# Graph attention on one core: exponentials in SBUF, rounds of three tiles, sums read by ScalarE and scaled by GpSimd

### What is the reference?

```python
att = jnp.exp(jnp.einsum('ehd,ehd->eh', Q[receivers], K[senders]) / sqrt(DK))
denom = jax.ops.segment_sum(att, receivers, num_segments=N)
att = att / denom[receivers]
msg = att[:, :, None] * V[senders]
agg = jnp.zeros((N, HEADS, DV), dtype=V.dtype).at[receivers].add(msg)
out = jax.nn.relu(agg).reshape(N, HEADS * DV)
out = jax.nn.relu(out @ Wa + ba)
```

### What was edited?

The exponentials no longer go back into PSUM but into a new SBUF tile es with four buffers; VectorE reads them from there, and att has five buffers in place of three. The scores wait for the exponential of tile n-3 and no longer for its multiply. TensorE issues the scores of three tiles and then the sums of three tiles. VectorE keeps the transposes and the inversion of the denominators (five steps, from the fifth to the ninth multiply of a set). The sums themselves are read by ScalarE (Relu, PSUM to the SBUF tile numS, two a set), and GpSimd multiplies them by the inverted denominators into aggT, two products of 32 x 416 a set, followed by a drain.

```diff
--- before.py
+++ after.py
@@ -39,6 +39,7 @@
 THIRDS = [(0, 416), (416, 416), (832, 418)]
 WIDE = 448
 SETS = HEADS // 2 * len(THIRDS)
+EB, AB, GP = 4, 5, 3
 TINY = 1.2e-38
 
 
@@ -269,7 +270,9 @@
         aggT = ph("aggT", [128, 2, NQ], F32, 70)
         Kst = ph("Kst", [128, 4, N], F32R, 0)
         Qst = ph("Qst", [128, 4, N + 2], F32R, 96)
-        att = ph("att", [P, 3, 2, 420], F32, 116)
+        att = ph("att", [P, AB, 2, 420], F32, 134)
+        es = ph("es", [P, EB, 2, 420], F32, 150.5)
+        numS = ph("numS", [128, 2, WIDE], F32, 116)
         sumsT = ph("sumsT", [128, WIDE], F32, 125.875)
         rden = ph("rden", [128, WIDE], F32, 127.625)
         dens = ph("dens", [128, WIDE // 32], F32, 133.5)
@@ -389,7 +392,7 @@
         oh_made, c_sum, c_read = sem("oh_made"), sem("c_sum"), sem("c_read")
         levels_made, cx_made = sem("levels_made"), sem("cx_made")
         s_made, s_exp, att_made, att_used = sem("s_made"), sem("s_exp"), sem("att_made"), sem("att_used")
-        head_kept = sem("head_kept")
+        head_kept, num_kept, den_read, den_made = sem("head_kept"), sem("num_kept"), sem("den_read"), sem("den_made")
         st_used = sem("st_used")
         wr_scaled, hT_scaled, hT_scaled2 = sem("wr_scaled"), sem("hT_scaled"), sem("hT_scaled2")
         z_made, z_out = sem("z_made"), sem("z_out")
@@ -556,6 +559,16 @@
                 w, m = i // 2, i % 2
                 gp.dma_start(qk_d[w, 0, 128 * m:128 * m + 128, :], qk_hi[:, i % 2, :].bitcast(F32)).then_inc(qk_out[i], 16)
                 gp.dma_start(qk_d[w, 1, 128 * m:128 * m + 128, :], qk_lo[:, i % 2, :].bitcast(F32)).then_inc(qk_out[i], 16)
+
+            for i in range(SETS):
+                o, w = THIRDS[i % 3]
+                gp.wait_ge(num_kept, 2 * i + 2)
+                gp.wait_ge(den_made, i + 1)
+                for j in range(2):
+                    h = 2 * (i // 3) + j
+                    nc.gpsimd.tensor_tensor(aggT[32 * (h % 4):32 * (h % 4) + 32, h // 4, o:o + w],
+                                            numS[32 * j + 32:32 * j + 64, i % 2, 0:w], rden[32 * j + 32:32 * j + 64, 0:w], ALU.mult)
+                gp.drain().then_inc(head_kept, 1)
 
             z_v = z_d.rearrange("(t p) d -> t p d", p=P)
 
@@ -889,7 +902,7 @@
             V_.memset(ps[:, 6 * 512:].rearrange("p (b n) -> p b n", b=2)[:, :, THIRDS[2][1]:WIDE], 1.0)
             v.drain()
 
-            def keep_heads(i, step):
+            def invert(i, step):
 
 
                 pair, (o, w) = i // 3, THIRDS[i % 3]
@@ -898,39 +911,34 @@
                     if step == 0:
                         v.wait_ge(att_used, T * i + T)
                     c = slice(224 * step, (224, w32)[step])
-                    V_.transpose(sumsT[:, c], sums_of(i, 0, 128, w32)[:, c])
+                    k = V_.transpose(sumsT[:, c], sums_of(i, 0, 128, w32)[:, c])
+                    if step == 1:
+                        k.then_inc(den_read, 1)
                 elif step == 2:
                     v.drain()
                     V_.tensor_scalar(dens[:, 0:w32 // 32], sumsT[:, 0:w32:32], TINY, None, ALU.add)
                     v.drain()
                     V_.reciprocal(dens[:, 0:w32 // 32], dens[:, 0:w32 // 32])
-                elif step < 5:
+                else:
                     if step == 3:
                         v.drain()
+                        at_least(v, head_kept, i)
                     c = slice(7 * (step - 3), (7, w32 // 32)[step - 3])
-                    V_.transpose(rden[:, 32 * c.start:32 * c.stop].rearrange("p (b q) -> p b q", q=32),
-                                 dens[:, c].unsqueeze(2).to_broadcast([128, c.stop - c.start, 32]))
-                else:
-                    if step == 5:
-                        v.drain()
-                    j, half = divmod(step - 5, 2)
-                    h = 2 * pair + j
-                    c = slice(208 * half, (208, w)[half])
-                    k = V_.scalar_tensor_tensor(aggT[32 * (h % 4):32 * (h % 4) + 32, h // 4, o + c.start:o + c.stop],
-                                                sums_of(i, 96 * j, 32, w)[:, c], 0.0, rden[32 * j + 32:32 * j + 64, c], ALU.max, ALU.mult)
-                    if step == 8:
-                        k.then_inc(head_kept, 1)
+                    k = V_.transpose(rden[:, 32 * c.start:32 * c.stop].rearrange("p (b q) -> p b q", q=32),
+                                     dens[:, c].unsqueeze(2).to_broadcast([128, c.stop - c.start, 32]))
+                    if step == 4:
+                        k.then_inc(den_made, 1)
 
             for n in range(SETS * T):
                 i, s, pair, o, w = set_of(n)
                 v.wait_ge(s_exp, n + 1)
-                if n >= 3:
-                    v.wait_ge(att_used, n - 2)
-                V_.tensor_tensor(att[:, n % 3, :, 0:w], scores_of(n, w), C[:, s, o:o + w].unsqueeze(1).to_broadcast([P, 2, w]), ALU.mult).then_inc(att_made, 1)
-                if i >= 1 and s >= 1:
-                    keep_heads(i - 1, s - 1)
-            for step in range(9):
-                keep_heads(SETS - 1, step)
+                if n >= AB:
+                    v.wait_ge(att_used, n - AB + 1)
+                V_.tensor_tensor(att[:, n % AB, :, 0:w], es[:, n % EB, :, 0:w], C[:, s, o:o + w].unsqueeze(1).to_broadcast([P, 2, w]), ALU.mult).then_inc(att_made, 1)
+                if i >= 1 and 4 <= s < 9:
+                    invert(i - 1, s - 4)
+            for step in range(5):
+                invert(SETS - 1, step)
             def spread(src, mvt, t, made):
 
                 V_.bn_stats(st[:, t, :], src)
@@ -1235,11 +1243,24 @@
                 reads("cT", u)
                 S_.copy(C[:, t, 512 * part:512 * part + n], bank(TURNS.bank("cT", u), n, P)).then_inc(act_read, 1)
 
+            def keep_sums(i, j):
+
+                o, w = THIRDS[i % 3]
+                if j == 0:
+                    a.wait_ge(den_read, i + 1)
+                    at_least(a, head_kept, i - 1)
+                S_.activation(numS[32 * j + 32:32 * j + 64, i % 2, 0:w], sums_of(i, 96 * j, 32, w), ACT.Relu).then_inc(num_kept, 1)
+
             for n in range(SETS * T):
                 i, s, pair, o, w = set_of(n)
                 a.wait_ge(s_made, n + 1)
-                b = scores_of(n, w)
-                S_.activation(b, b, ACT.Exp, scale=float(DK) ** -0.5).then_inc(s_exp, 1)
+                if n >= EB:
+                    a.wait_ge(att_made, n - EB + 1)
+                S_.activation(es[:, n % EB, :, 0:w], scores_of(n, w), ACT.Exp, scale=float(DK) ** -0.5).then_inc(s_exp, 1)
+                if i >= 1 and s >= 8:
+                    keep_sums(i - 1, s - 8)
+            for j in range(2):
+                keep_sums(SETS - 1, j)
 
             def hidden_agg(c):
                 o, n = CHUNKS[c]
@@ -1532,7 +1553,7 @@
             def scores(n):
                 i, s, pair, o, w = set_of(n)
                 if n >= 3:
-                    pe.wait_ge(att_made, n - 2)
+                    pe.wait_ge(s_exp, n - 2)
                 for j in range(2):
                     h = 2 * pair + j
                     if s == 0 and i % 3 == 0:
@@ -1546,20 +1567,20 @@
                 i, s, pair, o, w = set_of(n)
                 pe.wait_ge(att_made, n + 1)
                 if s == 0 and i >= 2:
-                    pe.wait_ge(head_kept, i - 1)
+                    pe.wait_ge(num_kept, 2 * (i - 1))
+                    pe.wait_ge(den_read, i - 1)
                 for j in range(2):
-                    k = MM(sums_of(i, 64 * j, 64, w), V[:, s, pair, j:j + 2, :], att[:, n % 3, j, 0:w],
+                    k = MM(sums_of(i, 64 * j, 64, w), V[:, s, pair, j:j + 2, :], att[:, n % AB, j, 0:w],
                            start=s == 0, stop=s == T - 1, skip_group_check=True)
                 k.then_inc(att_used, 1)
 
-            scores(0)
-            scores(1)
-            for n in range(0, SETS * T, 2):
-                for k in (n + 2, n + 3):
-                    if k < SETS * T:
-                        scores(k)
-                sums(n)
-                sums(n + 1)
+            for n in range(GP):
+                scores(n)
+            for first in range(0, SETS * T, GP):
+                for n in range(first + GP, min(first + 2 * GP, SETS * T)):
+                    scores(n)
+                for n in range(first, first + GP):
+                    sums(n)
             def z_transposed(tiles):
                 for t in tiles:
                     pe.wait_ge(z_made, t + 1)
```

### What does the profiler show before the change?

The page is one execution under the profiler, slowest core; times in us unless marked ns, Lnnn a source line. Parts: engine busy times, 40 slices in busy tenths (PEclk is TensorE's granted clock), DMA queues, the critical chain, the costliest instruction groups (busy, mean ns, idle before and its releaser), DMA issues.

```text
span 917.7 us, 11968 instructions
## 1 busy us (share of the span) xinstructions
PE 867.1 (94%) x3974; PEld 493.1 (54%) x3974; DVE 520.5 (57%) x1360; ACT 286.0 (31%) x560; POOL 157.3 (17%) x192
## 2 busy tenths in 40 slices
PE   4999998999989999999999989999999999987898
PEld 2565556645677434434456677557456557443364
DVE  7687776666676999999756673221222221222372
ACT  4531110201205666565434421213212213111273
POOL 6100004100000000000000401344322222233340
PEclk9999998999999999999999989999999999997999
DMA  9410000001319150510211433888898888896622
GB/s 267 158 47 0 1 1 1 1 0 40 129 57 214 34 113 1 113 46 1 91 34 46 174 131 128 299 290 301 278 322 290 291 301 285 290 329 215 176 73 90
DMA packets 41338, 129.79 MB, mean 141 GB/s; under 512 B 8393, under 2 KB 8835, under 8 KB 40639
## 3 DMA queue, kind: packets, MB, share of 16 engines
q1 hardware_dynamic: 32955, 110.76, 37.6%
q0 software_dynamic: 7872, 17.94, 5.3%
q10 hardware_dynamic: 452, 0.34, 0.2%
HBM read 118.48 MB, written 19.68 MB: 151 GB/s over the span
## 4 chain that ended last, share of the span: by engine, by line
PE 77%; DVE 8%; DMA 5%; issue 4%; DVEq 3%; ACT 2%; POOL 1%; SPq 1%; POOLq 0%; ACTq 0%
PE ps L1551 8%; PE ps L1461 8%; PE ps L1637 7%; PE ps L1711 7%; PE ps L1729 6%; PE ps L1623 5%; PE ps L1540 5%; PE ps L1439 4%; PE ps L1495 4%; PE ps L1588 4%; PE ps L1504 4%; PE ps L1422 3%; DMA Zg<-z_d,gat 3%; DVE att L929 2%; PE ps L1579 2%
## 5 line engine op out<-in xcount | busy, mean ns | idle before, releaser
L1071 DVE TENSOR_SCALAR hgT<-ps,cols 128x128 f32<-128x128 f32 x148 | 50.5, 403 | 154.2 <-PE ps L1701 148.9
L929 DVE TENSOR_TENSOR att<-ps,C 125x832 f32<-125x832 f32 (+1 forms) x120 | 119.2, 1005 | 5.5 <-ACT ps L1242 4.7
L1242 ACT ACTIVATE ps<-ps 125x832 f32<-125x832 f32 (+1 forms) x120 | 96.4, 848 | 62.4 <-PE ps L1540 62.4
L1551 PE MATMUL ps<-att,V 125*64 125x416 f32 (+1 forms) x480 | 100.8, 530 | 1.5 <-DVE att L929 1.0
L1328 ACT COPY eo<-ps 128x512 f32<-128x512 f32 x36 | 21.1, 585 | 201.8 <-PE ps L1729 201.8
L1711 PE MATMUL ps<-W,hgT 128*64 128x256 f32 x576 | 75.0, 406 | 0.4 <-DVE hgT L1071 0.4
L1623 PE MATMUL ps<-hT,Ws_s 128*128 128x250 f32 x320 | 73.9, 386 | 0.4 <-issue 0.4
L1637 PE MATMUL ps<-Ws_s,hsT 128*125 128x512 f32 x160 | 73.3, 599 | 0.0
L1461 PE MATMUL ps<-mW,xnT 128*125 128x512 f32 x160 | 72.2, 594 | 0.0
L1729 PE MATMUL ps<-W,ehT 128*64 128x512 f32 x288 | 68.0, 593 | 1.3 <-ACT ehT L1320 1.3
L1540 PE MATMUL ps<-Qst,Kst 128*125 128x416 f32 (+1 forms) x240 | 66.1, 386 | 2.1 <-DVE att L929 1.2
(11 more groups left out here) (251 smaller groups left out, 1231.9 us busy)
## 6 DMA issues: line engine op xcount, KB each, us to landing
W<-in_W SPq DMA_DIRECT2D x144, 512.0 KB, 6.8
Kst<-qk_d SPq DMA_DIRECT2D x32, 156.2 KB, 5.4
Qst<-qk_d SPq DMA_DIRECT2D x32, 156.2 KB, 5.6
Yt<-y_d SPq DMA_DIRECT2D x10, 448.0 KB
Ws_s<-in_Ws SPq DMA_DIRECT2D x2, 2048.0 KB, 9.6
qk_d<-qk_hi POOLq DMA_DIRECT2D x4, 625.0 KB, 3.4
qk_d<-qk_lo POOLq DMA_DIRECT2D x4, 625.0 KB, 4.6
z_d<-yz POOLq DMA_DIRECT2D x10, 250.0 KB, 2.7
```

The costliest lines, as they stand in the source:

```text
L929: V_.tensor_tensor(att[:, n % 3, :, 0:w], scores_of(n, w), C[:, s, o:o + w].unsqueeze(1).to_broadcast([P, 2, w]), ALU.mult).then_inc(att_m ...
L1071: i = V_.tensor_scalar(hgT[:, u, k, :], bank(u, 128, 128, k * 128), col("g1", k), col("b1ln", k), ALU.mult, ALU.add)
L1242: S_.activation(b, b, ACT.Exp, scale=float(DK) ** -0.5).then_inc(s_exp, 1)
L1551: k = MM(sums_of(i, 64 * j, 64, w), V[:, s, pair, j:j + 2, :], att[:, n % 3, j, 0:w], start=s == 0, stop=s == T - 1, skip_group_check=True)
```

### What were the times without the change?

| what | value |
|---|---|
| median of 3 runs | 913.76 us (912.28 to 913.98) |
| the profiled execution: its time, its span | 919.47 us, 917.7 us |
| busy over the span: PE, DVE, ACT, POOL | 94%, 57%, 31%, 17% |
| attention stage, first and last start of the sums' matmuls (L1551) | 292.4 to 450.1 us |
| a stretch of 13 us in it (368 to 381): busy PE, DVE, ACT, POOL | 12.99, 12.48, 8.03, 0.00 us |
| the first 13 us of it (290 to 303): share of the DMA engines | 0.91 |
| TensorE idle before the weight loads of the sums, until a multiply (L929) ended | 26.5 us, 57 times |
| TensorE idle before the weight loads of the scores, until a multiply (L929) ended | 15.2 us, 33 times |

### What was expected?

With the scalings off VectorE, TensorE was to pace every attention round. From 913.8 us, 8.8 us saved by that pacing, 4 us by fewer changes between scores and sums, and 1 us of added wait gave 902 us, range 897 to 909.

### Faster or slower?

Change in run time: -0.64%.

| | before | changed |
|---|---|---|
| median, 19 runs each | 913.98 us (910.81 to 919.57) | 908.06 us (904.94 to 915.96) |
| ratio of the times | | 0.9936, 95% interval 0.9916 to 0.9956 |
| span of the profiled execution | 917.7 us | 905.5 us |
| first score matmul to first projection matmul | 288.79 to 450.59, 161.8 us | 286.55 to 443.63, 157.1 us |
| one set in the steady part (first multiply to first multiply, mean of seven sets) | 13.31 us | 12.98 us |

The last three rows are worked out from start and end times in the two traces. The change is faster by 0.6%, about 5.9 us. The stage shows 4.7 us of it, inside the interval of 4 to 7.7 us that the ratio gives. The two profiled executions differ by 12.2 us, but 2.2 us of that lie ahead of the stage and 5.3 us behind it, in work that the change doesn't touch.

What follows compares the result with a forecast made beforehand.

Steps and rivals of the forecast that it cites:

- VectorE set part of the pace before: Attention stage: VectorE's scaling of the sums sets two rounds in five, 2.89 to 2.92 us apart; TensorE the others, 2.49 us.
- The multiplies read SBUF in place of PSUM, which should not lengthen them. TensorE then paces every round: Attention stage: VectorE's multiplies stay at 1.0 us; TensorE paces all rounds, 12.45 us a set, saving 8.8 us.
- 8.8 and 4 us: Attention stage savings: 0.4 us x 2 rounds x 11 sets as TensorE paces; 20 x 2 x 0.1 us from fewer changes.
- The rival named in the forecast: GpSimd's products and all-SBUF multiplies disturb each other: multiplies about 1.15 us, sets 13.5, time 916; within 0.2% 0.05, slower 0.07.
- VectorE's own load: Attention stage after the change: ten multiplies, four transposes and the inversion, about 12.0 us a set against TensorE's 12.45.
- The cost of changing between scores and sums: TensorE, attention stage: each change assumed to cost 0.1 us; 40 rounds in place of 60 save 4 us.
- The wait before the projection: End of the attention stage: first projection waits for set 10's scaled sums through ScalarE and GpSimd; 1 us allowed.
- ScalarE and GpSimd have room: Attention stage, per set: ScalarE 10.2 us with two Relu reads, under 12.45; GpSimd about 2.5 us, far from full.

### Why was the prediction right in its sign and wrong in its size?

Forecast were 902 us with a range of 897 to 909 and a saving of 12 us; measured were 908.06 us beside 913.98, a saving of 5.9 us. The number lies in the range only by its edge, and the saving is half of the forecast one. Point by point:

**VectorE set part of the pace before: right.** The forecast said that the four products beside the multiplies made two rounds in five 2.9 us long in place of 2.5. With the products handed to ScalarE and GpSimd alone, everything else as before, the sets (ten tiles each) shortened from 13.31 to 12.65 us and the time from 915.93 us on that chip to 906.55 us (ratio 0.9897).

**"The multiplies read SBUF in place of PSUM, which should not lengthen them. TensorE then paces every round": the step that failed, and the main cause of the measured outcome.** The first half holds while GpSimd is idle: multiplies took 0.97 to 1.03 us with the exponentials in either memory. But the products moved to GpSimd read SBUF, and a multiply with two SBUF inputs that starts while a product runs takes 1.9 us, and the product 1.7 us in place of 1.06. In each set two of ten multiplies are hit, and VectorE, freed of 4 x 0.37 = 1.5 us, loses about 2 x 0.9 = 1.8 us. It stayed the pacing engine, busy 12.72 us of a set of 12.98. With the products and the division left out VectorE was busy only 11.16 us a set, TensorE paced it, the sets took 12.00 us and the kernel 900.83 us (ratio 0.9829 in place of 0.9936). So the stretch ate about 1 us a set, 11 us in all, close to twice what the change gained. For this case, in which nothing disturbs the multiplies, the forecast's sum was near: it had 8.8 and 4 us, together 12.8, and 11 sets became 1.3 us shorter each, 14 us. With the same products but exponentials in PSUM, no multiply was above 1.031 us: it needs both, the exponentials in SBUF and the work on GpSimd. Each half of the change is harmless alone; the conflict is between them. The whole change gained less a set (0.33 us) than the handing over by itself (0.66 us).

The Trainium skill, page "SBUF — State Buffer", section "Who interferes with whom", says that a VectorE instruction with two SBUF inputs contends with a GpSimd instruction that reads SBUF, because its second input comes through a read interface that both share, and that one with at most one SBUF input does not contend outside the 2-port modes. Both halves agree with this case: 1.9 us with two SBUF inputs, at most 1.031 us with one in PSUM. The page also says, in its section "Terms", that the shared pair is held for a whole instruction and the other side fully blocks. That fits the alternating ends, 350.61, 351.54, 352.43, 353.36 and 354.24 us, and the 11 multiplies already running when a product started, which took 0.98 to 0.99 us.

**The rival named in the forecast was this mechanism.** It had the mean multiply at 1.15 us (measured 1.144), but a set of 13.5 us and 916 us. The sets took 12.98 us. The 13.5 us are a sum of durations (10 x 1.15, four transposes and the inversion), and successive VectorE instructions overlap in the trace: in the changed kernel the durations of a set add up to 13.7 us, but the engine is busy for 12.72. The same sum made VectorE's own load 12.0 us in the forecast, where 11.16 were measured with no product beside it. It got a chance of 0.12 with all that ends without a gain, and it was not asked what it does to the forecast time when it comes only in part.

**The cost of changing between scores and sums: too small.** The forecast took 0.1 us a change, 4 us in all. Undisturbed rounds of two take 2.49 us and of three 3.58 us. If a round is a fixed part plus a part per tile, a tile is 1.09 us and the fixed part 0.31 us, 0.15 us a change: 20 rounds fewer are 6.2 us. The sets show it: 12.67 against 12.00 us, both without the products, 7.4 us in 11 sets. Beside the slow multiplies VectorE did not hide this gain, though it is the busier engine: with rounds of two the changed kernel took 13.77 us a set and 919.26 us, no faster than before, and with rounds of three 12.98 us. With rounds of two TensorE stood still at the slow multiplies, and VectorE afterwards waited for exponentials.

**Step by step, from set lengths.** Before: 13.31 us. The handing over alone: 12.65. Then exponentials in SBUF with the deeper buffers, the earlier release of the banks and the inversion later in the set, rounds still of two: 13.77, the conflict. Then rounds of three: 12.98. Without the conflict the second step changes nothing: with the products left out and rounds of two the sets took 12.67 us.

**The wait before the projection: right.** The forecast allowed 1 us; it was 1.17 us, for GpSimd's drain.

**ScalarE and GpSimd have room: right.** The two Relu reads took 0.51 us each, and ScalarE was busy 9.07 us of 12.98. GpSimd's two products took 3.5 us a set in place of the 2.5 us forecast, stretched by the same conflict; alone they would have taken 2.1.

The sum after the fact, from start times: the 11 distances between the first multiplies of the sets fell by 6.1 us together, 1.8 of it in the first set, where nothing is scaled and only buffers and rounds count; from the last of them to the projection it took 1.4 us longer; net 4.7 us of the stage.

What stays open: how the gain of 0.3 us a set that remained with the scaling put back on VectorE (13.31 to 13.01 us) divides among the deeper buffers, the earlier release of the score banks and the longer rounds. They were not run one by one. Nor was the combination that these runs point to, exponentials left in PSUM with the handing over and rounds of three.

### What carries over to other kernels?

Before work is moved to GpSimd, list what VectorE reads beside it. Here a VectorE multiply with two SBUF inputs lost about 0.9 us, a little less than one undisturbed GpSimd product takes, when it started while a product ran (19 of 20 cases); the same multiply with one input in PSUM lost nothing. Moving an operand from PSUM to SBUF can therefore cost nothing by itself and still undo another part of the same change, so judge the parts together, by the spread of the durations and not by their mean.

Do not add up the durations of VectorE's instructions to get its load: here they overlap in the trace, and the sum was 1 us a set too high. And do not count on the busier engine to hide what the other one saves: rounds of three in place of two saved 0.67 us a set without the conflict and 0.79 us with it, and the conflict cost 0.98 to 1.10 us a set with either.

### What did the runs show of the hardware?

- VectorE multiply, 125 x 832, f32, two SBUF inputs: 0.97 to 1.03 us alone, 1.88 to 1.92 us when started while a GpSimd product runs in 19 of 20 cases with rounds of three (the other took 1.68 us), 0.98 to 0.99 us when a product starts behind it (11 cases). The same with one input in PSUM: 0.97 to 1.03 us alone and beside a product.
- GpSimd product, 32 x 416, f32, SBUF: 1.06 to 1.08 us alone, 1.63 to 1.77 us beside multiplies with two SBUF inputs. Only 32 partitions of GpSimd's operands were in use, and a multiply over 125 partitions was held up all the same.
- Both sides lose: 19 of the 20 slow multiplies about 0.9 us each, and the products beside them 0.6 to 0.7 us each.
- The granted clock of TensorE differs between executions of one kernel, and the time with it: in 25 runs of the kernel before, the seven at a mean clock of 0.981 or less took 918.0 to 920.1 us and the six at 0.987 or more took 910.1 to 915.6 us.
